# All values of a unit in one stretch of TensorE, with the probabilities in a ring of 12 heads

**Trace summary.** How to read it: one execution, slowest core, us unless ns; L and a number is a source line. 1 busy time by engine, 2 the same in 40 slices (tenths; PEclk the granted TensorE clock), 3 DMA queues, 4 the chain that set the end, 5 groups by cost and what they waited for, 6 DMA issues and landing times.

```text
span 1069.6 us, 25244 instructions
## 1 busy us (share of the span) xinstructions
PE 985.5 (92%) x8241; PEld 615.7 (58%) x8241; DVE 840.0 (79%) x1963; ACT 719.1 (67%) x1566; POOL 422.7 (40%) x829
## 2 busy tenths in 40 slices
PE   5886689999999999999999999999999999999940
PEld 2443456666666666666666666666666666666520
DVE  7997387778888788777878778777788878878666
ACT  4266357777777777777777777777777777777755
POOL 7440344443344333444334333344334433343045
PEclk9899699999999999999999999999999999999975
DMA  7000497677766777767776677767776677667002
GB/s 203 15 0 1 141 277 202 198 206 204 201 202 199 205 203 200 200 199 209 201 203 200 199 208 203 199 198 203 208 202 200 199 203 206 197 201 206 12 1 78
DMA packets 226062, 186.89 MB, mean 175 GB/s; under 512 B 18298, under 2 KB 204302, under 8 KB 225934
## 3 DMA queue, kind: packets, MB, share of 16 engines
q1 hardware_dynamic: 221038, 184.10, 60.2%
q10 hardware_dynamic: 4896, 1.18, 0.5%
HBM read 93.87 MB, written 90.18 MB: 172 GB/s over the span
## 4 chain that ended last, share of the span: by engine, by line
PE 83%; DVE 2%; ACT 1%; POOL 1%; DMA 1%; issue 1%; SPq 0%; ACTq 0%; POOLq 0%
PE bank_c L703 20%; PE bank_a L678 19%; PE bank_b L690 16%; PE bank_j L725 4%; PE bank_j L655 4%; PE bank_j L657 4%; PE bank_j L665 4%; PE bank_j L660 4%; PE bank_j L732 4%; PE bank_j L729 2%; PE bank_j L713 1%; ACT node L187 1%; POOL nb_inv L172 1%; DVE na_stats L141 0%; DMA qs<-parts_scratch 0%
## 5 line engine op out<-in xcount | busy, mean ns | idle before, releaser
L778 ACT ACTIVATE probs<-bank_b 128x512 f32<-128x512 f32 x768 | 457.4, 597 | 244.9 <-PE bank_b L690 244.2
L838 DVE TENSOR_REDUCE neg_max<-bank_a 128x2 f32<-128x512 f32 x768 | 525.7, 686 | 122.3 <-PE bank_a L678 115.6
L678 PE MATMUL bank_a<-ks,qs 112*128 112x256 bf16 x1536 | 299.0, 276 | 6.7 <-DMA qs<-parts_scratch 4.2
L690 PE MATMUL bank_b<-qs,ks 115*128 115x256 bf16 x1536 | 294.4, 273 | 0.3 <-DMA qs<-max_rows 0.2
L703 PE MATMUL bank_c<-probs,values 128*32 128x256 f32 x3072 | 245.2, 391 | 0.2 <-ACT probs L778 0.2
L678 PEld LDWEIGHTS bank_a<-ks,qs 112*128 112x128 bf16 x1536 | 119.0, 98 | 194.9 <-DVE neg_max L838 119.6
L897 POOL TENSOR_TENSOR q_parts<-q_rest,zeros 128x256 bf16<-128x256 f32 x96 | 69.8, 727 | 272.6 <-DVE q_rest L852 272.5
L690 PEld LDWEIGHTS bank_b<-qs,ks 115*128 115x128 bf16 x1536 | 149.8, 98 | 23.1 <-ACT probs L778 2.8
L897 POOL TENSOR_TENSOR k_parts<-k_rest,zeros 128x256 bf16<-128x256 f32 x96 | 70.0, 729 | 200.1 <-DVE k_rest L849 200.1
L703 PEld LDWEIGHTS bank_c<-probs,values 128*32 128x32 f32 x3072 | 60.6, 108 | 85.6 <-issue 79.1
L849 DVE SCALAR_TENSOR_TENSOR k_rest<-bank_j,b_k,k_parts 128x256 f32<-128x256 f32 x96 | 46.4, 484 | 58.6 <-ACT k_parts L787 58.6
(11 more groups left out here) (140 smaller groups left out, 1108.0 us busy)
## 6 DMA issues: line engine op xcount, KB each, us to landing
ks<-parts_scratch SPq DMA_DIRECT2D x96, 448.0 KB, 4.0
qs<-parts_scratch SPq DMA_DIRECT2D x96, 448.0 KB, 3.8
parts_scratch<-k_parts SPq DMA_DIRECT2D x192, 192.0 KB, 2.4
parts_scratch<-q_parts SPq DMA_DIRECT2D x192, 192.0 KB, 2.4
parts_scratch<-k_parts SPq DMA_DIRECT2D x96, 64.0 KB, 2.1
parts_scratch<-q_parts SPq DMA_DIRECT2D x96, 64.0 KB, 2.1
x<-in_L_attn_u SPq DMA_DIRECT2D x8, 256.0 KB, 6.0
out<-node SPq DMA_DIRECT2D x8, 256.0 KB, 2.4
```

The source lines that it names most:

```text
L678: ins = nc.tensor.matmul(bank_a[h % 2][:, t * SEQ:(t + 1) * SEQ], q_[0:STACK, h, t * P:(t + 1) * P], k_[0:STACK, h, :], start=True, stop=True)
L690: ins = nc.tensor.matmul(bank_b[h % 2][:, t * SEQ:(t + 1) * SEQ], k_[:, h, t * P:(t + 1) * P], q_[:, h, :], start=True, stop=True)
L778: nc.scalar.activation(probs[:, h, :], bank_b[h % 2][:, :], ACT.Exp).then_inc(exp_done, 1)
L838: nc.vector.tensor_reduce(neg_max[u % 2][:, h * TILES:(h + 1) * TILES], bank_a[h % 2][:, :].rearrange("p (t k) -> p t k", t=TILES), axis=A ...
```

**Starting point.**

| what | us |
|---|---|
| median of 3 runs (lowest to highest) | 1069.49 (1069.06 to 1070.03) |
| the profiled execution: its time | 1071.41 |
| the profiled execution: its span | 1069.6 |
| PE (TensorE) busy in the span | 985.5 (92%) |
| DVE (VectorE) busy | 840.0 (79%) |
| ACT (ScalarE) busy | 719.1 (67%) |

**Computes.**

```python
q = ew[c, 0] * (nodes[in_q] @ We[eq] + be[eq])
k = ew[c, 1] * (nodes[in_k] @ We[ek] + be[ek])
v = ew[c, 2] * (nodes[in_v] @ We[ev] + be[ev])
qh, kh, vh = [(a @ W).reshape(B, S, H, dh) for a, W in ((q, Wq[c]), (k, Wk[c]), (v, Wv[c]))]
scores = jnp.einsum('bqhd,bkhd->bhqk', qh, kh) / jnp.sqrt(dh)
attn = jax.nn.softmax(scores, axis=-1)
ctx = jnp.einsum('bhqk,bkhd->bqhd', attn, vh).reshape(B, S, d)
nodes[c] = act_w[c] * (ctx @ Wo[c]) + q
```

**Patch.** The 32 matmuls of a unit's values are one stretch, behind head 2 of the step that follows its exponentials. `probs` becomes a ring of 12 heads, so that the exponentials of the next unit's first four heads have a place while the values are still to come. The waits on `pv_done` count units instead of halves.

```diff
+RING = 12
-        probs = sb("probs", [P, HEADS, TILES * SEQ])
+        probs = sb("probs", [P, RING, TILES * SEQ])
...
-        def pe_values(pe, u, half, key_tiles):
-            if key_tiles[0] == 0:
-                if half == 0 and u >= 1:
-                    pe.wait_ge(ctx_drained, u)
-                pe.wait_ge(drained["v"], u + 1)
-                pe.wait_ge(exp_done, HEADS * u + HALF * (half + 1))
-            for t in key_tiles:
-                for j in range(HALF):
...
-            if key_tiles[-1] == TILES - 1:
-                ins.then_inc(pv_done, 1)
+        def pe_values(pe, u):
+            if u >= 1:
+                pe.wait_ge(ctx_drained, u)
+            pe.wait_ge(drained["v"], u + 1)
+            pe.wait_ge(exp_done, HEADS * (u + 1))
+            for half in range(2):
+                for t in range(TILES):
+                    for j in range(HALF):
+                        h = HALF * half + j
+                        ins = nc.tensor.matmul(bank_c[32 * j:32 * j + 32, half * SEQ:(half + 1) * SEQ],
+                                               values[u % SLOTS][:, t, h, :], probs[:, (HEADS * u + h) % RING, t * SEQ:(t + 1) * SEQ],
+                                               start=(t == 0), stop=(t == TILES - 1), skip_group_check=True)
+            ins.then_inc(pv_done, 1)
...
                 if h == 2:
...
                     if exists(e):
-                        pe_values(pe, e, 1, (1,))
+                        pe_values(pe, e)
...
         def act_exp(act, u, h):
             act.wait_ge(b_written, HEADS * u + h + 1)
-            if u >= 1:
-                act.wait_ge(pv_done, 2 * u + h // HALF - 1)
-            nc.scalar.activation(probs[:, h, :], bank_b[h % 2][:, :], ACT.Exp).then_inc(exp_done, 1)
+            n = HEADS * u + h
+            if n >= RING:
+                act.wait_ge(pv_done, (n - RING) // HEADS + 1)
+            nc.scalar.activation(probs[:, n % RING, :], bank_b[h % 2][:, :], ACT.Exp).then_inc(exp_done, 1)
```

More of the change, by code:

```diff
@@ L744, in pe_step @@
                     pe_projection(pe, "q", s)
[L745 to L749, removed]
+                if h == 1 and exists(p):
+                    pe_projection(pe, "k", s)
                 if h == 2:
@@ L758, in pe_step @@
                     pe_context(pe, "t1", s)
[L759 to L768, removed]
+                if h == 5 and exists(p):
+                    pe_projection(pe, "qh", s)
+                if h == 6 and exists(e):
+                    pe_context(pe, "t2", s)
                 if h == 7 and exists(e):
@@ L807, in act_step @@
                 if h == 3 and exists(e):
-                    act.wait_ge(pv_done, 2 * e + 2)
+                    act.wait_ge(pv_done, e + 1)
                     if e >= 1:
@@ L877, in dve_step @@
                     if w >= SLOTS:
-                        dve.wait_ge(pv_done, 2 * (w - SLOTS) + 2)
+                        dve.wait_ge(pv_done, w - SLOTS + 1)
                     n = w // BATCH
```

**After the run.** Run time went down by 0.68%.

| | before | after |
|---|---|---|
| median (lowest to highest), us | 1069.42 (1068.22 to 1070.03) | 1061.63 (1060.73 to 1065.03) |
| ratio, 95% interval | | 0.9932 (0.9918 to 0.9946) |
| profiled execution: span, us | 1069.6 | 1060.6 |

What follows compares the result with a forecast made beforehand. TensorE was taken to set the 9.23 us step; one stretch spares it 0.73 us, to 8.50, then VectorE's loop limits at 8.65. Saving 0.58 us in each of 96 steps, 56 us, gave 1014 us, range 996 to 1042.

Steps and rivals of the forecast that it cites:

- TensorE sets the time where the change acts: Before the change, TensorE is busy for all of a 9.23 us step; VectorE works 7.42 us, ScalarE 6.61.
- A stretch loses about 0.24 us at its edges, and one in place of four spares 0.73 us: Values' stretches on TensorE: edges cost 0.1 + 0.14 us each; one stretch brings TensorE's step to 8.50 us.
- Then VectorE's loop decides, 8.65 us: VectorE's 5.56 us from fourth maximum to next first, plus 2.95 us until the next scores: 8.5, with signals 8.65.
- the loop through the first maximum and the scores of head 2: VectorE's next first maximum frees the bank for head 2's scores; shifted scores, small transpose, values and next scores follow.
- 0.58 us less in each of 96 steps: Whole kernel: the step falls to 8.65 us, saving 56 us over 96 steps.
- that VectorE's loop comes next after TensorE's own work: With TensorE's step at 8.50 us, VectorE's loop was taken as the next limit, 8.65 us with signals.
- the long stretch doesn't keep four heads side by side and takes 2.6 us: Strongest way to slower: VectorE idles through the values' stretch, about 9.35 us a step, 1081 us; slower given 0.07.

**Why the forecast of 1014 us was wrong, with the right sign.**

The main cause of the small gain: the change removed the stretch of values that stood between the context's second transpose and the output projection, and with it the cover of a path through ScalarE. From the shifted scores of head 6 (the seventh of eight) through their exponential on ScalarE (0.60 us) and the copy to `ctx_nt` behind it (0.37 us) to the projection it takes 1.42 us. In the kernel before, TensorE had 1.55 us of work over that path; the change took 0.67 of it away, a stretch of 0.57 and its entry of 0.1. TensorE's matmuls stand in the program's order in every timeline here, so it waits for the rest, and the step, in which TensorE does one unit's worth of every stage, became 9.12 us where TensorE's own work is 8.5. Two kernels with the same two stretches of 16 matmuls, one with the first stretch behind the transpose (head 6) and one with it ahead (head 5), took 1028.16 and 1085.62 us: place alone was worth 57 us. With the projection multiplied by data that it needn't wait for, the changed kernel took 1036.06 us in place of 1061.63.

**"TensorE sets the time where the change acts": right before, wrong after.** In the kernel before, it was busy for 9.23 of 9.23 us of a step. After, it waits 0.4 us a step for an engine that is busy for only 67% of the span.

**"A stretch loses about 0.24 us at its edges, and one in place of four spares 0.73 us": right.** The stretch of 32 took 1.86 us, forecast 1.85. With the projection freed of its wait and four of VectorE's eight maxima taken over half of the scores, the step was 8.53 us, 0.70 less than before; forecast was 8.50 for TensorE alone. That kernel took 1011.07 us. The Trainium skill bears on this in "TensorEngine Tiling (Array Packing)", section "Key Properties": a change of the tiling mode drains TensorE. The trace fits that: entering a stretch of matmuls on 32 columns costs 0.1 us, leaving it about 0.14, and merging stretches got these back. That a drain is what takes this time, no run here shows by itself.

**"Then VectorE's loop decides, 8.65 us": the kind of limit right, its place and size wrong, and second in rank.** VectorE takes each row's maximum of the raw scores, and the scores alternate between two banks. I closed the loop through the first maximum and the scores of head 2. Each bank of scores is freed by the maximum two heads earlier, and the binding one was that of head 6, which frees the bank for head 0 of the next step. VectorE stands idle for 1.15 us across the stretch, then works without a pause from the fourth maximum to the seventh (busy for 3.20 of 3.23 us); from the scores of head 3 to those of head 0 this takes 4.49 us, and TensorE's work from head 0 to head 3, the stretch in it, 4.31. The sum is 8.80 us, which is what the step measured with the projection freed. Halving four maxima as well took it to 8.53.

**"0.58 us less in each of 96 steps": somewhat too many steps.** A step shorter by 0.43 us gave 35 us, one shorter by 0.70 gave 59, which is 82 to 85 steps' worth. At 8.65 us a step the kernel would have taken about 1021 us, an estimate from these two, still far below 1061.63.

**The step that failed: that VectorE's loop comes next after TensorE's own work.** The sum had no term for what each removed stretch had covered, and the path through ScalarE was in neither the sum nor the way to a slower kernel; ScalarE had been set aside for its 6.61 us of work a step. At 9.12 us it lies 0.32 above VectorE's loop and 0.6 above TensorE's work, so it took 0.6 of the 0.73 us. The rows of the kernel before already held it: from the scores of head 6 to the end of the copy 1.28 us (510.77 to 512.05), against 0.88 us of work left beside it. Halving the four maxima alone, with the projection still waiting, left 1062.09 us, the same as the change: the two waits don't add up, the longer one hides the shorter.

**The way to a slower kernel, "the long stretch doesn't keep four heads side by side and takes 2.6 us", didn't come:** it took 1.86 us, not 2.6.

One repair that was tried, to move the projection behind head 0 of the next step, took 1071.63 us, no better than before. TensorE then waited for VectorE's maximum of head 6 instead. The move put the projection's 0.43 us into VectorE's loop: 8.80 + 0.43 = 9.23 us.

Left open: another order on ScalarE, or the copy on another engine, wasn't tried. In the rows of after, the transpose that the copy reads ended at 505.48 (505.10 and 0.38), and the copy started at 505.79, behind the exponential of head 6 in ScalarE's order. Started 0.3 us earlier it would have left about 0.1 of the projection's 0.4 us of waiting; that is an estimate from these rows, and VectorE's loop would then limit the step at about 8.80.

**What to carry to other kernels.**

Before you move work off a place in an in-order engine's queue, ask what latency it covered there: take the next instruction that waits for another engine, and compare that path's length with the work that is left in front of it (here 1.42 us and 0.88). A long uninterrupted stretch also starves the consumer of the other banks, so, where two banks alternate, follow the loop of writer and reader through every head, not only through the one beside the stretch. Two stretches, one of which stayed where a copy needed covering, gave 1028.16 us; a single one gave 1061.63.

**What the runs showed of the hardware.**

32 matmuls on 32 columns each, four beside each other, kept up their rate: eight took 0.57 us in the kernel before, 16 took 1.01 and 32 took 1.86, which is 0.43 for each further eight. A projection that had waited for its data also held TensorE for longer than one that had not: 0.51 us (506.30 to 506.81) in the changed kernel, 0.43 (503.09 to 503.52) in the kernel before. Its weight load had begun 0.03 us ahead of it (506.27), where in the kernel before it began 0.10 ahead (512.22 for 512.32).

At both edges of a stretch the weight load was not ahead either: in the changed kernel that of the values began at 509.25 for 509.26, and that of the scores behind them at 511.12 with its matmul, while that of the next shifted scores began 0.11 us ahead (511.24 for 511.35).
